# The last attention group and the first output chunks: who adds, and in which step

### What is the reference?

```python
def attn(x, qkv_w, qkv_b, proj_w, proj_b):            # x: (4, 2048, 512), 16 heads of 32
    q, k, v = split(x @ qkv_w.T + qkv_b)
    a = softmax(q @ k.T / sqrt(32))                   # 2048 x 2048 for each batch and head
    return (a @ v) @ proj_w.T + proj_b

xn = layernorm(x)
out = x + attn(xn, ...) + ffn(xn, ...)                # ffn: two experts of 8, picked by the first token
```

### What was edited?

In the last group VectorE makes the eight pair additions and the joins, which GpSimd and accumulating DMAs made before. The first output chunk's splits move from the end of the group before into the fifth step of the last; its 48 products stand in steps five to eight, eight in each, and 16 behind the group. The third chunk's input is loaded ahead of the second chunk's addend, into a slot of the ring; some buffers and banks are placed anew.

```diff
--- before.py
+++ after.py
@@ -798,20 +798,21 @@
             return front.space[:, piece * CC * TOK:(piece + 1) * CC * TOK].rearrange("p (c n) -> p c n", n=TOK)
 
         def unrounded(name, at):
-            return nc.alloc_sbuf_tensor_at(name, [P, CC, TOK], F32, offset=at)
+            return nc.alloc_sbuf_tensor_at(name, [P, CC, TOK], F32, offset=at)[:, :, :]
 
         piece = CC * TOK * 4
         o_first, w_f = unrounded("o_first", front.at), unrounded("w_f", front.at + piece)
         o_hi, o_lo = [old_keys(2), old_keys(1)], [old_keys(3), old_keys(0)]
         w_hi, w_lo = old_keys(4), old_keys(5)
-        o_in = [unrounded(f"o_in{i}", at) for i, at in enumerate((keys1_at, queries_at, keys1_at + piece, keys1_at + 2 * piece))]
-        y_in = [v_sb[0][:, :, :].rearrange("p (t k) d -> p t (k d)", t=TT)] + [p_sb[:, slot, :, :] for slot in range(2, 5)]
+        o_in = [unrounded("o_in0", keys1_at), unrounded("o_in1", queries_at), p_sb[:, 2, :, :], unrounded("o_in3", keys1_at + piece)]
+        y_in = [v_sb[0][:, :, :].rearrange("p (t k) d -> p t (k d)", t=TT), p_sb[:, 3, :, :], p_sb[:, 4, :, :],
+                unrounded("y_in3", keys1_at + 2 * piece)]
         OUT_BANKS = st_ps + [mx_ps[2]]
-        FIRST_BANKS = [mx_ps[2], mx_ps[3], mx_ps[2], mx_ps[0]]
+        FIRST_BANKS = [mx_ps[2], mx_ps[0]] * 2
 
         O_IN, Y_IN = [0, 64, 16, 16], [64, 16, 16, 16]
         w_ld, w_hi_done, w_lo_done = sem("w_ld"), sem("w_hi_done_c"), sem("w_lo_done_c")
-        first_ld, first_hi = sem("first_ld"), sem("first_hi")
+        first_ld, first_hi, last_joined = sem("first_ld"), sem("first_hi"), sem("last_joined")
         o_ld = [sem(f"o_ld{i}") for i in range(NCH)]
         y_ld = [sem(f"y_ld{i}") for i in range(NCH)]
         out_st = [sem(f"out_st{i}") for i in range(NCH)]
@@ -904,9 +905,8 @@
             return [n for n in range(-SB, 0) if bank(G, n) == bank(0, m)][0] + 1
 
 
-
-        OUT_STEP = 7
-        ADD_AT = [3, 5, 7]
+        OUT_FROM, OUT_STEP = 4, 8
+        OUT_HELD = (NP - OUT_FROM) * OUT_STEP
 
         assert units_of(AHEAD - 1)[-1] == UN - 1 and "".join(STEPS).count("U") == UN and TURNED >= RING
         assert all(step.count("S") == 8 for step in STEPS)
@@ -1024,7 +1024,7 @@
                     turn(L, False, False)
                 turn(TURNS - 1, False, True)
                 def load_o(b, i):
-                    sp.dma_start(o_in[i][:, :, :], o_d[bass.ds(b * HQ, HQ), :, i * TOK:(i + 1) * TOK].rearrange("q p n -> p q n")).then_inc(o_ld[i], 16)
+                    sp.dma_start(o_in[i], o_d[bass.ds(b * HQ, HQ), :, i * TOK:(i + 1) * TOK].rearrange("q p n -> p q n")).then_inc(o_ld[i], 16)
 
                 def load_y(b, i):
                     sp.dma_start(y_in[i], y_d[bass.ds(b * N + i * TOK, TOK), :].rearrange("(t p) n -> p t n", p=P)).then_inc(y_ld[i], 16)
@@ -1044,13 +1044,15 @@
 
                 sp.wait_ge(pair_done, (NQ * QC - 1) * NA + 6)
                 sp.wait_ge(pv_done, NQ * QC * KT - 4)
+                load_o(0, 2)
                 load_y(0, 1)
+                sp.wait_ge(o_ld[2], O_IN[2])
+                load_y(0, 2)
                 sp.wait_ge(st_ready, NQ * QC * SK)
-                for i in range(2, NCH):
-                    load_o(0, i)
-                    load_y(0, i)
+                load_o(0, 3)
+                store_out(0, 0)
+                load_y(0, 3)
                 load_o(1, 0)
-                store_out(0, 0)
                 next_o(0, 1)
                 store_out(0, 1)
                 next_y(0, 0)
@@ -1137,9 +1139,10 @@
                     pool.wait_ge(pair_done, at * NA + NP)
                     pool.tensor_tensor(p_pair[:, a, :, :], p_pair[:, a, :, :], p_pair[:, b, :, :], ALU.add).then_inc(pair_done, 1)
 
-                for at in range(NQ * QC):
+                for at in range(NQ * QC - 1):
                     group(at)
-                normalise(NQ * QC)
+                for count in range(NQ * QC - 1, NQ * QC + 1):
+                    normalise(count)
 
             @block.scalar
             def _(act):
@@ -1242,10 +1245,10 @@
                     dve.wait_ge(hi_done, c + 1)
                     dve.tensor_tensor(o_lo[0][:, c, :], o_first[:, c, :], o_hi[0][:, c, :].bitcast(F32), ALU.subtract).then_inc(lo_done, 1)
 
-                def split_second():
+                def split_second(c0, c1):
 
                     dve.wait_ge(o_ld[1], O_IN[1])
-                    for c in range(CC):
+                    for c in range(c0, c1):
                         dve.tensor_copy(o_hi[1][:, c, :], o_in[1][:, c, :]).then_inc(first_hi, 1)
                         dve.wait_ge(first_hi, c + 1)
                         dve.tensor_tensor(o_lo[1][:, c, :], o_in[1][:, c, :], o_hi[1][:, c, :].bitcast(F32), ALU.subtract).then_inc(lo_done, 1)
@@ -1262,6 +1265,51 @@
                     dve.wait_ge(y_ld[i], Y_IN[i] + b * 16)
                     dve.wait_ge(prod_done, b * NCH * TT + i * TT + t + 1)
                     dve.tensor_tensor(y_in[i][:, t, :], bank[:, :], y_in[i][:, t, :], ALU.add).then_inc(out_added, 1)
+
+                AT = NQ * QC - 1
+                A, B_, C_, D_ = pair_slots(AT)
+
+                def last_pair(i, slot):
+
+                    dve.wait_ge(exp_done, AT * SK + 8 * i + 8)
+                    n = AT * KT + 2 * i
+                    dve.tensor_tensor(p_pair[:, slot, :, :], p_sb[:, n % SLOTS, :, :], p_sb[:, (n + 1) % SLOTS, :, :],
+                                      ALU.add).then_inc(pair_done, 1)
+
+                def last_join(into, slot, adds, joins):
+                    dve.wait_ge(pair_done, AT * NA + adds)
+                    if joins:
+                        dve.wait_ge(last_joined, joins)
+                    dve.tensor_tensor(p_pair[:, into, :, :], p_pair[:, into, :, :], p_pair[:, slot, :, :], ALU.add).then_inc(last_joined, 1)
+
+                def last_group(j):
+
+                    if j == 1:
+                        dve.wait_ge(joined, AT * NJ * 16)
+                        dve.wait_ge(pair_done, AT * NA)
+                        last_pair(0, A)
+                    elif j == 2:
+                        last_pair(1, B_)
+                    elif j == 3:
+                        last_join(A, B_, 2, 0)
+                        dve.wait_ge(sum_done, AT * NS - 1)
+                        last_pair(2, C_)
+                    elif j == 4:
+                        dve.wait_ge(sum_done, AT * NS)
+                        last_pair(3, D_)
+                        for c in range(CC):
+                            split_first(c)
+                        last_join(A, C_, 3, 1)
+                    elif j == 5:
+                        last_pair(4, B_)
+                        last_join(D_, B_, 5, 2)
+                    elif j == 6:
+                        last_pair(5, C_)
+                        add_out(0, 0, 0, FIRST_BANKS[0])
+                        split_second(0, 2)
+                    elif j == 7:
+                        split_second(2, CC)
+                        add_out(0, 0, 1, FIRST_BANKS[1])
 
                 def turn(L, first, last):
                     for g in range(G):
@@ -1269,11 +1317,8 @@
                             if last and g == G - 2 and j == AHEAD:
                                 for c in range(CC):
                                     split_w(c)
-                            if last and g == G - 1 and j in ADD_AT:
-                                t = ADD_AT.index(j)
-                                add_out(0, 0, t, FIRST_BANKS[t])
-                            if last and g == G - 1 and j == 4:
-                                split_second()
+                            if last and g == G - 1:
+                                last_group(j)
                             ahead = 2 if j >= AHEAD else 1
                             units = 0
                             for i, step in enumerate(STEPS[j]):
@@ -1291,15 +1336,19 @@
                                     gather(L * G + g - 1, j + NP, PLACE[j, i], read_count(L, g, part_before(j + NP), first, last))
                             if j == AHEAD - 1 and not (last and g + ahead >= G):
                                 rows(L * G + g + 2, read_count(L, g, PLACE[j, STEPS[j].rindex("U")], first, last))
-                            if last and g == G - 2 and j == NP - 1:
-                                for c in range(CC):
-                                    split_first(c)
 
                 turn(0, True, False)
                 for L in range(1, TURNS - 1):
                     turn(L, False, False)
                 turn(TURNS - 1, False, True)
-                add_out(0, 0, TT - 1, FIRST_BANKS[TT - 1])
+                dve.wait_ge(sum_done, AT * NS + 1)
+                last_pair(6, A)
+                last_join(D_, C_, 6, 3)
+                last_pair(7, B_)
+                add_out(0, 0, 2, FIRST_BANKS[2])
+                dve.wait_ge(pair_done, AT * NA + NP)
```

(20 more changed lines are left out.)

### What does the profiler show before the change?

The page is one execution under the profiler, slowest core; times in us unless marked ns, Lnnn a source line. Parts: engine busy times, 40 slices in busy tenths (PEclk is TensorE's granted clock), DMA queues, the critical chain, the costliest instruction groups (busy, mean ns, idle before and its releaser), DMA issues.

```text
span 4708.5 us, 66595 instructions
## 1 busy us (share of the span) xinstructions
PE 4633.4 (98%) x24396; PEld 2956.0 (63%) x24396; DVE 3196.4 (68%) x5300; ACT 2393.6 (51%) x4649; POOL 3223.1 (68%) x1118
## 2 busy tenths in 40 slices
PE   8999999999999999999999999999999999999989
PEld 6887877878855555555555555555555555555457
DVE  4333232332288888888888888888888888888844
ACT  2111121121136666666666666666666666666631
POOL 1121211212259999999999999999999999999940
PEclk9999999999999999999999999999999999999999
DMA  5334253443435656656666566665666666656567
GB/s 168 112 112 141 82 157 94 121 134 107 128 92 128 136 130 137 135 132 139 133 136 135 129 138 132 135 136 129 137 134 134 137 133 135 136 129 136 118 205 258
DMA packets 264013, 633.55 MB, mean 135 GB/s; under 512 B 46852, under 2 KB 83716, under 8 KB 224776
## 3 DMA queue, kind: packets, MB, share of 16 engines
q0 software_dynamic: 36864, 268.45, 28.1%
q1 hardware_dynamic: 226824, 360.85, 27.1%
HBM read 224.96 MB, written 134.74 MB: 76 GB/s over the span
## 4 chain that ended last, share of the span: by engine, by line
PE 57%; POOL 6%; DMA 4%; issue 3%; ACT 1%; DVE 0%; SPq 0%; POOLq 0%; DVEq 0%; ACTq 0%
PE st_ps L1425 18%; PE o_ps L1351 16%; PE mx_ps L1339 16%; POOL p_pair L1100 5%; DMA p_pair<-p_pair 3%; PE mx_ps L1363 3%; PE st_ps L1371 2%; PE mx_ps L1371 1%; ACT p_sb L1175 1%; POOL o_inv L1094 0%; DMA o_in<-o_d 0%; POOL p_pair L1138 0%; PE mx_ps L1344 0%; POOL p_pair L1104 0%; DMA v_sb<-v_d 0%
## 5 line engine op out<-in xcount | busy, mean ns | idle before, releaser
L1210 DVE TENSOR_REDUCE unit_max<-mx_ps 128x1 f32<-128x512 f32 x4016 | 2456.0, 682 | 311.4 <-PE mx_ps L1339 309.0
L1175 ACT ACTIVATE p_sb<-st_ps 128x512 f32<-128x512 f32 x4096 | 2063.0, 625 | 867.9 <-PE st_ps L1425 867.9
L1100 POOL TENSOR_TENSOR p_pair<-p_sb 128x2048 f32<-128x2048 f32 x512 | 2474.1, 4880 | 12.3 <-ACT p_sb L1175 8.6
L1351 PE MATMUL o_ps<-p_sb,v_sb 128*32 128x512 f32 x8192 | 986.5, 599 | 0.4 <-DMA v_sb<-v_d 0.4
L345 POOL TENSOR_TENSOR h_lo<-h_f,h_hi 128x512 fp32r<-128x512 f32 x128 | 165.5, 1293 | 714.3 <-DVE h_hi L561 714.3
L1351 PEld LDWEIGHTS o_ps<-p_sb,v_sb 128*32 128x32 f32 x8192 | 213.7, 109 | 434.7 <-issue 283.3
L415 ACT ACTIVATE h_f<-rot,b_sb 128x512 f32<-128x512 f32 x128 | 88.2, 689 | 665.4 <-PE rot L608 663.4
L1104 POOL DMA_DIRECT2D p_pair<-p_pair x256 | 261.1, 1020 | 211.2 <-DMA p_pair<-p_pair 182.0
L1425 PE MATMUL st_ps<-q_x,k_x 97*128 97x512 f32 x1024 | 399.6, 412 | 1.1 <-ACT p_sb L1175 0.8
L1425 PE MATMUL st_ps<-front 97*128 97x512 f32 x1024 | 398.9, 410 | 1.7 <-ACT p_sb L1175 1.7
L1425 PE MATMUL st_ps<-q_x,front 97*128 97x512 f32 x1024 | 398.8, 410 | 0.0
(11 more groups left out here) (117 smaller groups left out, 5924.6 us busy)
## 6 DMA issues: line engine op xcount, KB each, us to landing
p_pair<-p_pair POOLq DMA_DIRECT2D x256, 1024.0 KB, 7.6
xt<-x SPq DMA_DIRECT2D x64, 256.0 KB, 2.7
stage<-w SPq DMA_DIRECT2D x32, 512.0 KB, 4.4
q_hi_d<-qk_hi SPq DMA_DIRECT2D x64, 256.0 KB, 2.9
q_lo_d<-qk_lo SPq DMA_DIRECT2D x64, 256.0 KB, 3.5
k_hi_d<-qk_hi SPq DMA_DIRECT2D x64, 256.0 KB, 2.6
k_lo_d<-qk_lo SPq DMA_DIRECT2D x64, 256.0 KB, 3.3
v_d<-v_out SPq DMA_DIRECT2D x64, 256.0 KB, 2.3
```

The source lines that it names most:

```text
L1100: pool.tensor_tensor(p_pair[:, slot, :, :], p_sb[:, n % SLOTS, :, :], p_sb[:, (n + 1) % SLOTS, :, :], ALU.add).then_inc(pair_done, 1)
L1175: act.activation(p_sb[:, (L * G * KT + n) % SLOTS, h, :], st_ps[bank(g, m)][:, :], ACT.Exp, scale=SCALE).then_inc(exp_done, 1)
L1210: dve.reduce_max(unit_max[:, n // 4, n % 4:n % 4 + 1], mx_ps[UNIT_PLACE[n] % RING][:, :], AX.X).then_inc(bank_read, 1)
L1351: op = pe.matmul(o_ps[rows, :], v_sb[u][:, kt, rows], p_sb[:, (L * G * KT + n) % SLOTS, h, :], start=(kt == 0), stop=(kt == KT - 1))
```

### How long did it take before?

| | before |
|---|---|
| time, median of 3 | 4712.45 us (4709.91 to 4714.14) |
| profiled execution, its own time | 4710.45 us |
| its span | 4708.5 us |
| TensorE busy | 4633.4 us (98%) |
| VectorE busy | 3196.4 us (68%) |
| ScalarE busy | 2393.6 us (51%) |
| GpSimd busy | 3223.1 us (68%) |
| mean granted TensorE clock | 0.993 |

### What was predicted before the run?

GpSimd's pair additions were taken to set the pace up to the last group, two TensorE halts to add there; a third chunk 5 us earlier plus 3 us of slow start gave 8 us: 4704 us, range 4698 to 4710.

### Did it help?

The kernel needs nearly the same time, 0.23% less.

| | before | after |
|---|---|---|
| time, median of 11 | 4709.72 us (4702.84 to 4714.14) | 4697.47 us (4695.17 to 4700.81) |
| span of the profiled execution | 4708.5 us | 4696.0 us |
| GpSimd busy | 3223.1 us | 3176.4 us |
| VectorE busy | 3196.4 us | 3198.6 us |

The ratio of after to before is 0.9977, 95% interval 0.9967 to 0.9986: the kernel is faster by 0.23%, the interval being 0.14% to 0.33%. (The 4712.45 us that stand ahead of the prediction are the first three of the eleven runs of before.)

What follows compares the result with a forecast made beforehand.

Steps and rivals of the forecast that it cites:

- The third chunk was to start 5 us earlier: Output stage, TensorE: third chunk starts at 4540.6 in place of 4545.57, 5 us earlier.
- the clock to give 3 us more: Third chunk's first 36 products, 10.98 us against 8.16 later: the slow start is not repeated, a further 3 us.
- the first term: Third chunk's earlier start on TensorE, 4540.6 against 4545.57: 5 us of the 8 us forecast.
- the time of the first chunk: Last group: 5 x 2.4 + 3 x 0.69 puts the first product at about 4496, the second chunk at 4529.7.
- Two halts: TensorE, kernel before: first output product waits until 4482.4 for VectorE's splits; third chunk's products wait for its load until 4545.57.
- the early halt: Last group, TensorE: first output product waits until 4482.4 for VectorE's splits, 5.03 us beside GpSimd instead of 0.69.
- The prediction's sum: From the first product at about 4496: about 24.5, about 2 and 7.3 us; second chunk at 4529.7, third at 4540.6.
- The third chunk's input was to be in time: Output stage: the third chunk's load leaves right after the group's store and is there for the start at 4540.6.
- The way to slower: VectorE falls behind with 13 additions of 2.8 us; second and third chunk wait, some 12 us more, about 4716; slower 0.07.

### Why was the prediction nearly right in size, and right in only part of its reasons?

The words used here: the last group is the end of the attention stage; behind it TensorE makes the output in chunks of 512 tokens, 48 products each, and VectorE first makes four splits of each chunk's input. Times after the mark count from VectorE's first copy of sums just ahead of the last group, at 4463.27 us in the kernel before and 4460.82 in the changed one; from there to the end the profiles show 240.36 and 230.32 us.

**The main cause.** The gain of 10 us comes from taking GpSimd's pair additions and its accumulating DMAs out of the last group. With only the pair additions moved to VectorE the kernel took 4696.10 us, ratio 0.9976; with the whole change 4697.47 us, ratio 0.9977; from the mark on the two took 230.07 and 230.32 us. GpSimd needs about 4.9 us for a pair addition where VectorE needs 2.29, and before the change it was busy with the last group until 4541, 78 us after the mark, while TensorE wants the third chunk's input split at 75. That held the third chunk in two ways. Its input landed at 78.3 us after the mark; with the additions alone on VectorE it landed at 69, having left 2.3 us earlier and taken 7.4 us instead of 14.29. And when it was made to land 8.5 us earlier, by loading it first in the kernel before, VectorE's four splits took 9.52 us beside GpSimd's additions instead of 2.5, and the halt fell only from 7.27 to 5.45 us. Without GpSimd's share both are gone, and with them 2.8 us of half clock behind the halt (36 products in 8.16 us instead of 10.98).

**The third chunk was to start 5 us earlier, and the clock to give 3 us more: right in what is saved, the first term too small.** The start came 7.2 us earlier and the clock gave back 2.8, and from there TensorE was full to the end, as forecast. The mis-sized term is the time of the first chunk. Its first product was put 32.7 us after the mark and stood at 31.4, mainly since five additions of 2048 columns lie ahead of it on VectorE, where 2.4 us were reckoned for each: they took 2.29 us and ran 2.2 us apart; from there to the second chunk 33.8 us were reckoned and 32.8 measured. In sum some 2.2 us, which is nearly all of the difference of 10.0 to the 8 forecast. The Trainium skill, VectorE: DVE Perf Modes, in the section on the TRN2 errata, gives (N+151)/0.96 ns for such an addition: 2291 ns for 2048 columns, with which this trace agrees (2.29 us).

**The measured median, 4697.47 us, lies 0.5 us under the range.** The forecast of 4704 was taken off 4712.45 us, the median of three runs; over eleven runs the kernel before had 4709.72. The ratio applied to 4712.45 gives 4701.6. The larger chance, 0.50, had gone to a change within 0.2%, and 0.43 to more; the measured 0.23% has an interval, 0.14% to 0.33%, that holds both.

**Two halts were named as what the kernel before adds: removing the first was worth nothing.** The change removed the early halt, in which TensorE waited for the splits beside GpSimd, and put a later one in its place: TensorE waits 4.17 us for VectorE's queue of additions, then runs at half clock. The second chunk starts at 64.2 us after the mark instead of 63.9. With the early halt left in place and the additions alone on VectorE it started at 63.7. In the changed kernel with the first chunk's splits moved ahead of a join and two pair additions it started at 58.6, and the kernel took 4692.91 us. The prediction's sum did have the second chunk some 2.5 us later than before, so it counted no gain from this halt.

It also misread the early halt in a detail: it said that the first product waited until 4482.4, but that was the product that needs the second split; the first one started at 4477.56, some 5 us before.

**The third chunk's input was to be in time because its load now leaves right after the group's store: it was in time, but the order was not why.** This step had the cause wrong, and GpSimd, which was the cause, stood in the prediction only for the group itself. With the old order in the changed kernel the load left 5 us later, and the third chunk started at the same 75.09 us. With the new order alone in the kernel before, it gained 2.1 us in its profile and nothing that the runs could tell from zero (ratio 0.9995, 0.9985 to 1.0005). With the whole change but the additions, which stayed on GpSimd, the kernel took 4705.29 us (ratio 0.9992, 0.9982 to 1.0002) and 235.58 us from the mark.

**The way to slower, VectorE falling behind with 13 additions, did not happen.** The third chunk's splits took 2.49 us and were done 5.7 us before they were needed. The 12 us put on this way stood without a working; 13 additions at 2.8 us instead of 2.4 make 5.2.

What stays open: how the load's 14.29 us in the kernel before divide. Each of two parts of the change alone shortened it: it took 5.93 us when it led the queue with GpSimd still at work, 7.4 us in the old order with the additions on VectorE, which also took the accumulating DMAs away and let the addend's load ahead of it leave 1.9 us before it instead of 0.44. That the load left 2.3 us earlier there goes with four small loads ahead of GpSimd's multiplication for the output of the group before, which took 2.0 us (median) instead of 5.6. No run took the accumulating DMAs away alone.

### What carries over to other kernels?

Ask of a slow helper engine not only what it delays inside its stage but when it ends: here GpSimd ran 14 us into the next stage, held back a load and stretched another engine's work there. Two obstacles can stand one behind the other, and lifting the first alone (the load order) shows almost nothing, while one part of a change can lift both; running each part by itself finds out which is worth keeping. When work is given to another engine, put what the bottleneck engine waits for ahead of it in that engine's queue: moving four splits of 0.7 us forward past three additions gained another 5.6 us in the profile.

### What did the runs show of the hardware?

A split on VectorE, a subtraction of two operands in SBUF, takes 0.69 us alone; beside GpSimd the first two of the first chunk ended 0.6 us behind the end of a GpSimd addition. In the kernel before, the timeline of GpSimd has

```profile
4466.71 4.82 POOL L1100 TENSOR_TENSOR p_pair<-p_sb 128x2048 f32<-128x2048 f32 x1
...
4471.81 5.09 POOL L1100 TENSOR_TENSOR p_pair<-p_sb 128x2048 f32<-128x2048 f32 x1
4476.98 4.87 POOL L1138 TENSOR_TENSOR p_pair<-p_pair 128x2048 f32<-128x2048 f32 x1
```

and the instructions of the splits' line (shortest, median and longest in ns):

```profile
L1243 DVE TENSOR_TENSOR front<-o_first,front x4: 679/5012/13585, 4463.9 to 4487.3; 128x512 fp32r<-128x512 f32 x4
```

The first of them started at 4463.9 and took 13.59 us, to 4477.5. It was not served when the addition then running ended (4465.8), but waited through a multiplication and two more of GpSimd's additions, which had all started after it, and ended 0.6 us behind the last. VectorE's output additions and copies of sums, with a PSUM operand, stayed at 0.69 us whether GpSimd was busy or not (one at 4493.14 beside an addition that GpSimd made from 4489.72 to 4494.30). The Trainium skill, SBUF — State Buffer, section Who interferes with whom, states that the one shared port pair between VectorE and GpSimd is "an exclusive lock", and that a VectorE instruction with two SBUF inputs contends with a GpSimd one that reads SBUF. The traces agree in both, 4 splits in 24.06 us beside GpSimd and in 2.49 us without it. That a waiting instruction can be passed over was not expected.
